# Folded query and key weights in a single-head attention, and another VectorE order in the many-head attentions

## What was changed

In l0x the query and key weights are multiplied together once, by TensorE at the end of l0a, where ScalarE copies the result to SBUF. The keys are then not formed: the scores are taken between the folded queries and the context itself, of which four buffers are kept instead of two. ScalarE, which used to copy the keys, copies the folded queries in place of VectorE. VectorE forms a term for each row (the product of the normalised row with a weight row, summed, plus a constant) and a shift from it and the row's maximum, ahead of the exponential. TensorE forms the values after the queries instead of before them, and VectorE adds their bias later in its turn.

In `heads_attention`, where there is no bias (l1a and l1x), VectorE instead of ScalarE copies the turned output to SBUF. The product by the cosines moves behind the reciprocal and the scaling of the output (l0a and l1x). In l1x the query projection is one plain float32 product instead of three products of parts, so that VectorE forms no low part of xn; VectorE sums the squares ahead of the output's scaling, and adds the epsilon in place of GpSimd.

```diff
-        xn_t = sb("xn_t", [P, 2, KC, S], F32R if split else F32)
-        if split:
+        xn_t = sb("xn_t", [P, 2, KC, S], F32R if x_split else F32)
+        if x_split:
...
-                elif rotated:
+                elif split:
+                    w_high, w_low, w_q = w_in
                     for c in range(KC):
-                        pe.matmul(qk_bank[:, 0:D], xn_t[:, par, c, :], w_in[:, c, 0:D],
+                        pe.matmul(qk_bank[:, 0:D], xn_t[:, par, c, :], w_q[:, c, 0:D],
                                   start=c == 0, stop=c == KC - 1)
...
+            def fold_weights():
+                for s, n in fold.loads:
+                    pe.wait_ge(s, n)
+                pe.wait_ge(qk_done, B)
+                for i in range(KC):
+                    for c in range(KC):
+                        pe.matmul(qk_bank[:, i * D:(i + 1) * D], fold.w_q[:, c, i * P:(i + 1) * P],
+                                  fold.w_k[:, c, :], start=c == 0, stop=c == KC - 1)
+                pe.wait_ge(qk_t_done, B)
+                for c in range(KC):
+                    pe.matmul(turn_bank[:, 0:D], fold.k_bias[:, c:c + 1].broadcast_to([P, P]),
+                              fold.w_q[:, c, :], start=c == 0, stop=c == KC - 1)
+                for i in range(KC):
+                    for c in range(KC):
+                        pe.matmul(turn_bank[:, D + i:D + i + 1], fold.w_k[:, c, i * P:(i + 1) * P],
+                                  fold.q_bias[:, c:c + 1], start=c == 0, stop=c == KC - 1)
+                for c in range(KC):
+                    last = pe.matmul(turn_bank[:, D + KC:D + KC + 1], k.ones[:],
+                                     fold.products[:, c:c + 1], start=c == 0, stop=c == KC - 1)
+                last.then_inc(fold.product_done, 1)
...
+            def by_cosines(b, tab):
+                dve.wait_ge(qk_done, b + 1)
+                waits(dve, rot_done, b)
+                cos = tab[:, 0:2 * HD].rearrange("p (a d) -> p a d", a=2)
+                dve.tensor_tensor(by_cos[:].rearrange("p (a h d) -> p a h d", a=2, h=H),
+                                  qk[:].rearrange("p (a h d) -> p a h d", a=2, h=H),
+                                  cos[:, :, None, :].broadcast_to([P, 2, H, HD]),
+                                  ALU.mult).then_inc(cos_done, 1)
...
-                if live(XN) and split and late:
-                    b = t - XN
-                    dve.wait_ge(xn_t_done, b + 1)
-                    waits(dve, v_p_done, b - 1)
-                    dve.tensor_tensor(xn_low[:, xp, :, :].rearrange("p c t -> p (c t)"), xn_tp,
-                                      xn_t[:, xp, :, :].rearrange("p c t -> p (c t)").bitcast(F32),
-                                      ALU.subtract).then_inc(xn_low_done, 1)
-                if live(PR) and rotated:
+                if live(PR) and rotated and not late:
                     b = t - PR
-                    if not late:
-                        dve.wait_ge(qk_p_done, b + 1)
-                        waits(dve, sin_done, b)
-                        dve.tensor_tensor(qk[:], qk_bank[:], qkv_bias[:, 0:2 * D],
-                                          ALU.add).then_inc(qk_done, 1)
-                    tab = rope if not late else seq(batch_rope, b)
-                    dve.wait_ge(qk_done, b + 1)
-                    waits(dve, rot_done, b)
-                    cos = tab[:, 0:2 * HD].rearrange("p (a d) -> p a d", a=2)
-                    dve.tensor_tensor(by_cos[:].rearrange("p (a h d) -> p a h d", a=2, h=H),
-                                      qk[:].rearrange("p (a h d) -> p a h d", a=2, h=H),
-                                      cos[:, :, None, :].broadcast_to([P, 2, H, HD]),
-                                      ALU.mult).then_inc(cos_done, 1)
-                    if late:
-                        dve.wait_ge(squared, b + 1)
-                        waits(dve, rms_done, b)
-                        dve.tensor_reduce(sum_sq[:], squares[:].rearrange("p (h d) -> p h d", d=HD),
-                                          axis=AX.X, op=ALU.add).then_inc(summed, 1)
+                    dve.wait_ge(qk_p_done, b + 1)
+                    waits(dve, sin_done, b)
+                    dve.tensor_tensor(qk[:], qk_bank[:], qkv_bias[:, 0:2 * D],
+                                      ALU.add).then_inc(qk_done, 1)
+                if live(PR) and late:
+                    b = t - PR
+                    dve.wait_ge(squared, b + 1)
+                    waits(dve, rms_done, b)
+                    dve.tensor_reduce(sum_sq[:], squares[:].rearrange("p (h d) -> p h d", d=HD),
+                                      axis=AX.X, op=ALU.add).then_inc(summed, 1)
+                    dve.wait_ge(summed, b + 1)
+                    dve.tensor_tensor(mean_sq[:], sum_sq[:], k.rms_eps[:], ALU.add).then_inc(rms_eps, 1)
...
-                if live(XN) and split and not late:
+                if live(PR) and rotated and not late:
+                    by_cosines(t - PR, rope)
+                if live(PR) and late:
+                    by_cosines(t - PR, seq(batch_rope, t - PR))
+                if live(XN) and x_split:
...
+                if live(PV) and turn_by_dve:
+                    b = t - PV
+                    dve.wait_ge(o_tp_done, b + 1)
+                    waits(dve, out_p_done, b)
+                    dve.tensor_copy(o_t[:].rearrange("p c t -> p (c t)"), o_tp).then_inc(o_t_done, 1)
...
-                if live(PV):
+                if live(PV) and not turn_by_dve:
...
+                if fold is not None and isinstance(t, int) and t == B + 2:
+                    act.wait_ge(fold.product_done, 1)
+                    act.activation(fold.w_qk[:].rearrange("p c n -> p (c n)"), qk_bank[:], ACT.Copy)
+                    act.activation(fold.row_weights[:], turn_bank[:, 0:D], ACT.Copy, scale=D ** -0.5)
+                    act.activation(fold.columns[:], turn_bank[:, D:D + KC + 1], ACT.Copy,
+                                   scale=D ** -0.5).then_inc(fold.folded, 1)
...
-                    pool.wait_ge(summed, b + 1)
-                    pool.tensor_tensor(sum_sq[:], sum_sq[:], k.rms_eps[:], ALU.add
-                                       ).then_inc(rms_eps, 1)
                     pool.wait_ge(rms_eps, b + 1)
                     waits(pool, rot_done, b)
-                    pool.tensor_tensor(rms[:], sum_sq[:], k.minus_half[:, 0:2 * H],
+                    pool.tensor_tensor(rms[:], mean_sq[:], k.minus_half[:, 0:2 * H],
                                        ALU.pow).then_inc(rms_done, 1)
             pipeline(pool, body, PV + 1, 4)
...
-                waits(sp, k_p_done, b - 1)
+            def load(b, buf):
...
-                    pe.wait_ge(k_t_done, b + 1)
                     waits(pe, exp_done, b)
                     for c in range(KC):
-                        last = pe.matmul(score_bank[:, 0:S], q_t[:, par, c, :], k_t[:, par, c, :],
+                        last = pe.matmul(score_bank[:, 0:S], q_t[:, par, c, :],
+                                         c_t[:, (phase - 2) % 4, c, :],
                                          start=c == 0, stop=c == KC - 1)
                     last.then_inc(scores_done, 1)
                 if live(1):
                     b = t - 1
-                    pe.wait_ge(c_loaded[other], 8 * (b - other) + 16)
-                    waits(pe, v_done, b)
-                    for c in range(KC):
-                        last = pe.matmul(v_bank[:, 0:D], c_t[:, other, c, :], w_in[:, c, 2 * D:3 * D],
-                                         start=c == 0, stop=c == KC - 1)
-                    last.then_inc(v_p_done, 1)
-                    waits(pe, k_t_done, b)
-                    for f in range(KC):
-                        for c in range(KC):
-                            last = pe.matmul(k_bank[:, f * S:(f + 1) * S],
-                                             w_in[:, c, D + f * P:D + (f + 1) * P],
-                                             c_t[:, other, c, :], start=c == 0, stop=c == KC - 1)
-                    last.then_inc(k_p_done, 1)
                     pe.wait_ge(xn_t_done, b + 1)
                     waits(pe, q_t_done, b)
                     for f in range(KC):
                         for c in range(KC):
                             last = pe.matmul(q_p[:, f * S:(f + 1) * S],
-                                             w_in[:, c, f * P:(f + 1) * P], xn_t[:, other, c, :],
+                                             w_qk[:, c, f * P:(f + 1) * P], xn_t[:, other, c, :],
                                              start=c == 0, stop=c == KC - 1)
                     last.then_inc(q_p_done, 1)
+                    buf = (phase - 1) % 4
+                    pe.wait_ge(c_loaded[buf], 4 * (b - buf) + 16)
+                    waits(pe, v_done, b)
+                    for c in range(KC):
+                        last = pe.matmul(v_bank[:, 0:D], c_t[:, buf, c, :], w_v[:, c, :],
```

(106 more changed lines are left out.)

45 lines of the change are left out of this document (23 added, 22 removed).

## The program it belongs to

```python
# layer 0: one head of width 256
Q = query @ Wq_w.T + Wq_b
K = key_ @ Wk_w.T + Wk_b
V = value @ Wv_w.T + Wv_b
attn = softmax((Q @ K.T) / sqrt(256))
y0 = attn @ V

# layer 1: 16 heads of width 16
q = rope(rms_norm(tgt @ Wq, q_norm_w), tgt_pos)
k = rope(rms_norm(src @ Wk, k_norm_w), src_pos)
v = src @ Wv
y1 = softmax(q @ k.T / 4) @ v @ Wo
```

## Baseline

| What | us |
|---|---|
| Median time (3 runs) | 1605.45 |
| The profiled execution's own time | 1607.56 |
| Its span in the profile | 1605.7 |

### Its profile

One profiled execution on the slowest core, in us unless ns is written; L12 is line 12 of the kernel. 1 busy time (PEld: TensorE's weight loads), 2 busy tenths in 40 slices (PEclk: granted clock), 3 DMA queues, 4 the chain that ended last, 5 costly groups with the idle time before them and its releaser, 6 DMA issues. The chain is left out here.

```text
span 1605.7 us, 45602 instructions
## 1 busy us (share of the span) xinstructions
PE 1344.8 (84%) x16073; PEld 1051.4 (65%) x16078; DVE 1214.2 (76%) x3021; ACT 716.7 (45%) x1718; POOL 644.9 (40%) x914
## 2 busy tenths in 40 slices
PE   1899999969997999996999999958888888812756
PEld 1677777749995777775777777737777777611323
DVE  4688888736776888885777777747888888576986
ACT  0455555533331111112555555525666666533843
POOL 2577777641112101021000000038888889433026
PEclk9999999979998999998999999958999999955977
DMA  8000000001110000000000000000000000010002
GB/s 284 2 1 0 0 0 0 3 11 31 32 33 1 1 0 0 0 0 1 2 0 0 0 0 1 2 14 15 14 13 13 14 16 11 2 54 0 1 14 92
DMA packets 31921, 27.19 MB, mean 17 GB/s; under 512 B 3032, under 2 KB 30048, under 8 KB 31584
## 3 DMA queue, kind: packets, MB, share of 16 engines
q1 hardware_dynamic: 30528, 25.64, 4.9%
q10 hardware_dynamic: 1312, 0.48, 0.1%
HBM read 21.92 MB, written 4.19 MB: 16 GB/s over the span
## 5 line engine op out<-in xcount | busy, mean ns | idle before, releaser
L698 POOL TENSOR_TENSOR l1x_rms<-l1x_sum_sq,minus_half 128x32 f32<-128x32 f32 x32 | 175.3, 5477 | 2.5
L1025 DVE SCALAR_TENSOR_TENSOR x_all<-l0f_pair,l0f_weight,x_all 128x256 f32 (+1 forms) x256 | 123.3, 482 | 34.2 <-PE l0f_pair L991 27.1
L459 DVE TENSOR_TENSOR l1a_probs_t<-l1a_probs_t,tables 128x512 f32<-128x512 f32 x128 | 85.2, 688 | 51.7 <-ACT l1a_probs_t L586 49.4
L122 POOL TENSOR_TENSOR l1a_var_eps<-l1a_mean_var,eps 128x1 f32<-128x1 f32 x32 | 6.1, 190 | 262.2 <-DVE l1a_mean_var L116 262.2
L688 POOL TENSOR_SCALAR_AFFINE_SELECT l0a_probs_t<-l0a_probs_t 128x512 f32<-128x512 f32 x128 | 95.2, 744 | 0.0
L444 DVE TENSOR_REDUCE l1x_neg_max<-l1x_scores 128x4 f32<-128x512 f32 x128 | 82.2, 684 | 10.2 <-PE l1x_scores L326 9.2
L991 PE MATMUL l0f_pair<-L_experts_high,l0f_xn_high 128*128 128x512 f32 x256 | 89.7, 432 | 0.0
L679 POOL TENSOR_TENSOR l0a_by_sin<-l0a_qk,tables 128x256 f32<-128x256 f32 x64 | 58.2, 929 | 76.8 <-DVE l0a_qk L509 76.8
L444 DVE TENSOR_REDUCE l0a_neg_max<-l0a_scores 128x4 f32<-128x512 f32 x128 | 79.5, 683 | 11.8 <-PE l0a_scores L338 10.3
L122 POOL TENSOR_TENSOR l0f_var_eps<-l0f_mean_var,eps 128x1 f32<-128x1 f32 x32 | 6.1, 189 | 199.1 <-DVE l0f_mean_var L116 199.1
L444 DVE TENSOR_REDUCE l1a_neg_max<-l1a_scores 128x4 f32<-128x512 f32 x128 | 79.5, 683 | 7.9 <-PE l1a_scores L338 7.7
(11 more groups left out here) (346 smaller groups left out, 4011.4 us busy)
## 6 DMA issues: line engine op xcount, KB each, us to landing
l0x_c_t<-in_ctx_t SPq DMA_DIRECT2D x32, 128.0 KB, 2.1
l1x_c_t<-in_ctx_t SPq DMA_DIRECT2D x32, 128.0 KB, 2.1
out<-x_all SPq DMA_DIRECT2D x8, 512.0 KB, 2.9
x_all<-in_x SPq DMA_DIRECT2D x1, 3584.0 KB, 13.2
L_experts_sb<-in_L_experts SPq DMA_DIRECT2D x1, 2048.0 KB, 12.1
L_attn_w_in_sb<-in_L_attn_w_in SPq DMA_DIRECT2D x2, 768.0 KB, 9.5
L_xattn_w_in_sb<-in_L_xattn_w_in SPq DMA_DIRECT2D x2, 768.0 KB, 14.7
l1f_down_raw<-in_w_down SPq DMA_DIRECT2D x1, 704.0 KB, 6.7
```

The costliest lines, as they stand in the source:

```text
L122: pool.tensor_tensor(n.var_eps[:, par, :], n.mean_var[:, par, 1:2], k.eps[:, 0:1], ALU.add).then_inc(n.eps_added, 1)
L459: dve.tensor_tensor(probs_t[:, g, :, :], probs_t[:, g, :, :], keep[:, None, :].broadcast_to([P, 4, S]), ALU.min).then_inc(zeroed, 1)
L698: pool.tensor_tensor(rms[:], sum_sq[:], k.minus_half[:, 0:2 * H], ALU.pow).then_inc(rms_done, 1)
L1025: dve.scalar_tensor_tensor(seq(x, b), pair_banks[e // 2][:, e % 2 * D:(e % 2 + 1) * D], weight[:, par, e:e + 1], seq(x, b), ALU.mult, ALU. ...
```

## Expected

The prediction took TensorE to set the pace in the single-head attention, with VectorE taking over after the change. Its terms, 9 + 9 + 14 + 3 - 2 = 33 us, gave 1572 us, with a range of 1552 to 1591.

## On the chip

The edit saved 1.0% of the run time.

The changed kernel takes 1587.27 us, the median of 4 runs (1586.47 to 1590.01), against 1605.28 us before on the same chip: a ratio of 0.9896, with a 95% interval of 0.9873 to 0.992. (A ratio here is not the quotient of the two medians, which is 0.9888 for this one; each quotient lies within its interval.) The time lies inside the predicted range, but the gain is 18 us where 33 were forecast.

The account below looks back on a forecast made before the run.

Parts of the forecast that it names:

- Single-head attention: Single-head attention (l0x): key products' 1.05 us leave TensorE, VectorE takes over at about 3.8 us; 0.27 us a batch, 9 us.
- the 3.2 us forecast: Single-head attention (l0x): without the key products TensorE could go at about 3.2 us a batch.
- The estimate of 3.8: Single-head attention (l0x): VectorE's order laid end to end, its 1.11 us wait included, comes to about 3.8 us a batch.
- Windowed attention: Windowed attention (l1a): idle VectorE takes the 0.38 us copy, easing TensorE's 0.31 us wait; about 0.28 us a batch, 9 us.
- Last attention: Last attention (l1x): shorter waits, copy off ScalarE, earlier power, less the output projection's wait behind the cosine product; 0.45 us a batch, 14 us.
- TensorE's waits for the low half and for the exponentials: Last attention (l1x): turning of the maxima waits 0.31 us for the low half, which disappears; scores wait 0.34 us for exponentials.
- an earlier start of GpSimd's power: Last attention (l1x): GpSimd's 5.48 us power begins some 0.3 us earlier, as its addition moves to VectorE.
- First attention and the folding: First attention (l0a): earlier output scaling may give 3 us; folding weights costs 2 us at its end, partly hidden under GpSimd's halving.
- The rival: Both changed attentions: VectorE's fixed order becomes the chain, 4.4 us a batch single-head, 0.3 more in the last; about 1617 us; slower 0.06.

## Review

### Why the time fell by 18 us and not by 33

**The main cause of the gain is two sublayers.** The single-head attention became 11.6 us shorter (141.4 to 129.8 us), because TensorE, busy without a pause before, no longer forms its keys. With only that attention and the folding of its weights changed, the kernel took 1598.45 us beside 1603.8 us before; the folding itself costs about 3 us of it. The attention over the context with 16 heads became 9.9 us shorter, mostly because VectorE's cosine product was moved: with it put back ahead of the sum of squares, and all else changed, the kernel took 1596.12 us, 9 us more.

**Single-head attention: forecast 9 us, measured 11.6. Right in mechanism; that the sizes are near is partly luck.** The prediction said that TensorE would be relieved of 1.05 us a batch, but that VectorE would take over at about 3.8 us, since it still sits through 1.11 us until GpSimd's reciprocal root arrives. The batch fell from 4.07 to 3.58 us, with the 1.11 us unchanged and 0.77 us of them idle. With two VectorE instructions moved into that idle time a batch took 3.45 us on average and the kernel 1580.65 us, so it was VectorE's order that kept back part of the gain; in those batches that took 3.37 us TensorE has no gap left, so the 3.2 us forecast for it were 0.17 us too short (and 4.07 less 1.05 would be 3.02). The estimate of 3.8 was 0.2 us too long. That is worth 7 us over 32 batches, and 4.4 us of it were lost again in a place that the prediction didn't look at: at the end, GpSimd's subtraction for the halves of the expert weights, of 4.51 us, held VectorE's multiply-and-sum for 4.69 us. With that halving held back until the last multiply-and-sum was done, the kernel took 1583.65 us.

**Windowed attention: forecast 9 us, measured nothing (326.8 to 326.2 us). This step failed.** The prediction took TensorE's 0.31 us wait for the last exponentials, and the copy on ScalarE among them, to be worth 0.28 us a batch. The wait did vanish, and the batch stayed at 9.42 us (9.53 in every fourth turn). In the changed kernel TensorE runs from the turning of the maxima (a transpose, at 802.62 us) to the end of the output projection (806.39) without a pause that the copy could shorten, and VectorE from the addition to x (806.53) through masking, statistics and maxima to the maxima's parts (811.97), which release the next turning (812.04). These are 3.77 and 5.44 us, with handovers of 0.14 and 0.07 us between them: the whole 9.42 us. The kernel before has the same ring: TensorE from 802.08 to 805.87 us, VectorE from 806.01 to 811.46, the next turning at 811.52. The exponentials' end isn't in it, so the wait was slack. With the copy back on ScalarE in both attentions the kernel took 1586.36 us, the same.

**Last attention: forecast 14 us, measured 9.9, for another reason. This step failed too.** The prediction counted TensorE's waits for the low half and for the exponentials, the copy that leaves ScalarE, and an earlier start of GpSimd's power. With only the cosine product put back, the two waits stayed away, and three turns of four took 9.75 us, as in the kernel before: with the cosine product in its old place, the end of the waits gained nothing. The copy gave nothing. The power had ended 0.29 us before VectorE's product that needs it started (1150.89 and 1151.18 us) before the change too. The order of the cosine product gave 8.2 of the 9.9 us (484.4 against 476.2 us); 1.7 us are left for all else, no more than the 2.4 us by which a sublayer that two kernels share can differ. The prediction had seen that product only as a delay of the copy behind it. In its old place it ran beside GpSimd's sine products, which made it 1.15 us long and not 0.68, and stood ahead of the sum of squares and of the output's scaling, for which TensorE then waited 0.94 us in the turn looked at, and 0.30 us in the changed kernel. In every fourth turn of the changed kernel the sine products catch the maxima's parts instead, and the turn takes 10.39 us and not 9.42.

**First attention and the folding: forecast 3 and -2 us, measured together 0.** Both terms were near: with the old order there, the same folding made the sublayer about 3 us longer (326.9 us, where it took 323.6 before and 323.7 in the changed kernel).

The rival, that VectorE's fixed order becomes the chain and makes both attentions over the context longer than before, was half there: the order became the chain in the single-head attention, at 3.58 us and not 4.4, and neither attention became longer. That the time lies in the range owes something to luck, as one term of 9 us came to nothing and one of 14 came from elsewhere.

### What to carry to other kernels

A wait on the busiest engine is worth its length only if it lies in the ring that closes from one batch to the next: lay the segments of that ring end to end, and if they already add up to the period, a wait outside them is slack. When work leaves the engine that sets the pace, sum the next engine's fixed order together with its idle waits, and fill those waits with work of a neighbouring batch. Look also at what GpSimd does beside each VectorE instruction, in the emptying of a pipeline too, and at more than one turn: here every fourth differed from the other three.

### What was not expected of the hardware

Several VectorE instructions with all their operands in SBUF were held by GpSimd's: a multiply-and-sum of 0.43 us took 4.69 us beside a subtraction of 4.51 us, a one-column shift of 0.22 us took 2.44 us, and the addition of epsilon took 0.41 us beside the sine products and 0.19 us when they had ended. A cast of 16 columns took 0.74 us beside the sine products and 0.17 us otherwise. The normalisation, with one wide operand in SBUF, took 1.95 us beside a cast of 1.89 us. An addition with one operand in PSUM took its usual 0.48 us beside the subtraction, and a reciprocal of one column its usual 0.16 us. The Trainium skill, in "SBUF — State Buffer", section "SBUF: two separate sides", says that the two engines share a pair of ports under an exclusive lock, which a VectorE instruction with two SBUF inputs, or in a mode that uses two ports, needs against a GpSimd instruction that reads SBUF, and which is held for the whole instruction. The trace agrees with that: the multiply-and-sum started 0.10 us after the subtraction and ended 0.28 us after its end.
